# Expert rows added batch by batch inside latent attention, one region for four stages

### Which function is being tuned?

```python
x = x + 0.5 * _L0_ffn_ref(_layernorm(x), ...)
x = x + _L0_attn_ref(_layernorm(x), ...)
x = x + 0.5 * _L0_ffn_ref(_layernorm(x), ...)
x = x + 0.5 * _L1_ffn_ref(_layernorm(x), ...)
x = x + _L1_attn_ref(_layernorm(x), ...)
x = x + 0.5 * _L1_ffn_ref(_layernorm(x), ...)
```

```python
qc = rms_norm(x @ wq_down, q_norm_w)
q_nope, q_pe = (qc @ wq_up), (qc @ wq_rope)
kvc = rms_norm(x @ wkv_down, kv_norm_w)
k_rope = apply_rope(x @ wk_rope)
scores = einsum(q, k) * scale
probs = softmax(scores + causal_mask)
out = einsum(probs, v).reshape(bs, seq_len, H * DV) @ wo
```

### Which lines change?

- **One region.** `nc.Block()` is opened once, in `program`, and handed to all stages; their semaphores come from the outer context. The meetings of all engines between stages are gone. The latent stage's VectorE waits for `la.kept` (26 copies) ahead of its first statistics.
- **Rows of the experts.** `m1` no longer adds its 16 tiles nor takes their statistics. In the latent stage SP loads the result rows into four buffers in piece 3 of `arena`; VectorE adds tiles 0 to 3 ahead of the heads (`add_rows`), and the others at the ends of the heads in `ADD_AT`. `first_rows(b)` makes statistics, scales and normalised rows of one batch: batch 0 ahead of the heads, batch b+1 at s = 5. When all tiles are added, SP loads piece 3 again (2 MB), and `m2` waits for nine loads instead of eight.
- **The order in a step.** On TensorE the side unit now stands ahead of the turning, on ScalarE its copy ahead of the copy of the turned probabilities. The units move: O to s = 2 to 5, X to 6 and 7, D to 8 and 9, norms to 10, rope to 11, qT to 13, K to 14 and 15. The first scores of a batch wait for its second K copy.
- **The last products.** Of tiles 0 and 1 the first six of eight pairs are multiplied at step 63, those of tiles 2 and 3 at step 64; pairs 7 and 8 follow behind the last values, and `out_done` comes after the second and the fourth tile.

```diff
-    X_AT, O_AT, D_AT, Q_AT, K_AT = (1, 2), (3, 4, 5, 6), (7, 8), 12, (13, 14)
-    LN_AT, STATS_AT, SCALES_AT, XD_AT, NORMS_AT, ROPE_AT = 0, 6, 7, 8, 9, 10
+    X_AT, O_AT, D_AT, Q_AT, K_AT = (6, 7), (2, 3, 4, 5), (8, 9), 13, (14, 15)
+    LN_AT, STATS_AT, SCALES_AT, XD_AT, NORMS_AT, ROPE_AT = 5, 6, 7, 8, 10, 11
+    NP, ADD_AT = 4, {0: 4, 1: 5, 2: 6, 3: 7, 6: 8, 8: 9, 11: 10, 14: 11, 17: 12, 20: 13, 24: 14, 28: 15}
+    PREPARED = H1 + PAIRS + 2
...
-        block = ctx.enter_context(nc.Block())
-        outs = [psA[:, 0:D], psA[:, 512:512 + D], psA[:, 1024:1024 + D], psP[:, 0:D]]
+        outs, OPENS = [psU[:, 0:D], psU[:, D:2 * D], psA[:, 0:D], psA[:, 512:512 + D]], (0, 2, 3)
...
             def scores(h, k):
                 if k == 0:
                     pe.wait_ge(q_ready, h + 1)
+                if k == 0 and h % H1 == 0:
+                    pe.wait_ge(u_free, u_index[("k", h // H1, 1)] + 1)
...
+            def last_product(t, lo, hi):
+                for c in range(lo, hi):
+                    ins = pe.matmul(outs[t], oT[((B - 1) * PAIRS + c) % RING][:, t * P:(t + 1) * P],
+                                    la.vo[:, c * D:(c + 1) * D], start=(c == 0 and t in OPENS), stop=(c == PAIRS - 1),
+                                    skip_group_check=True)
+                return ins
...
                 if S >= 3 and S % 2:
                     values((S - 3) // 2)
+                if side_unit(S):
+                    side(side_unit(S))
                 if 1 <= S <= HEADS:
                     turn(S - 1)
-                if side_unit(S):
-                    side(side_unit(S))
-            pe.wait_ge(o_copied, GP)
...
+                if S == HEADS - 1:
+                    pe.wait_ge(u_free, len(order))
+                    pe.wait_ge(o_copied, GP - 2)
+                    for t in (0, 1):
+                        last_product(t, 0, PAIRS - 2)
+                if S == HEADS:
+                    pe.wait_ge(exp_done, NBK * HEADS)
+                    for t in (2, 3):
+                        last_product(t, 0, PAIRS - 2)
+            for c in (PAIRS - 2, PAIRS - 1):
+                pe.wait_ge(o_copied, GP - PAIRS + c + 1)
+                for t in range(TPB):
+                    ins = last_product(t, c, c + 1)
+                    if c == PAIRS - 1 and t % 2:
+                        ins.then_inc(out_done, 1)
...
         @block.sync
         def _(sp):
-            (low, low_src), (high, high_src) = reloads
+            for t in range(TILES):
+                if t >= NP:
+                    sp.wait_ge(added, (t - NP + 1) * TOPK)
+                sp.dma_start(pk[t % NP], picked_rows(out_dram, t)).then_inc(picked[t % NP], 16)
+            (first, first_src), (low, low_src), (high, high_src) = reloads
+            sp.wait_ge(added, TILES * TOPK)
+            sp.dma_start(first, first_src).then_inc(experts_in, 16)
...
+            def add_rows(t):
+                xt = x[:, t * D:(t + 1) * D]
+                dve.wait_ge(picked[t % NP], 16 * (t // NP + 1))
+                for c in range(t * TOPK, (t + 1) * TOPK):
+                    if c % TOPK:
+                        dve.wait_ge(added, c)
+                    dve.scalar_tensor_tensor(out=xt, in0=pk[t % NP][:, c % TOPK * D:(c % TOPK + 1) * D], scalar=half_weight[:, c:c + 1],
+                                             in1=xt, op0=ALU.mult, op1=ALU.add).then_inc(added, 1)
+
+            def first_rows(b):
+                dve.wait_ge(added, (b + 1) * TPB * TOPK)
+                link(row_stats(dve, r, b))
+                scales(b, 0, TPB)
+                normal_rows(dve, x, b, mv, rstd, 0, xn, xn_ready)
...
-            layernorm(dve, r, 0, xn, xn_ready)
+            for t in range(TPB):
+                add_rows(t)
+            dve.wait_ge(la.kept, PREPARED)
+            first_rows(0)
...
+                if S in ADD_AT:
+                    add_rows(ADD_AT[S])
                 if s == LN_AT and b + 1 < B:
                     made(dve, ("x", b, 1))
-                    layernorm(dve, r, b + 1, xn, xn_ready)
+                    first_rows(b + 1)
```

More of the change, by code:

```diff
@@ L928, in moe_stage @@
                              "h_turned", "hT_ready", "y_done", "y_copied", "added"))
-        made, kept = sem("made"), sem("kept")
+        made, kept = sem("made"), latent.kept if latent is not None else None
         block_in = [sem(f"block_in{i}") for i in range(NX)]
@@ L955, in _ @@
                 sp.wait_ge(saved[n], 16 * (NBLK // NY))
[L956 to L964, removed]
-            if result is not None:
-                sp.wait_ge(result[1], 16 * TILES)
+            if result is not None:
+                out, written = result
+                for t in range(TILES + NP):
+                    if t >= NP:
+                        sp.wait_ge(added, (t - NP + 1) * TOPK)
+                    if t < TILES:
+                        sp.dma_start(pk[t % NP], picked_rows(out_dram, t)).then_inc(picked[t % NP], 16)
+                    if t >= NP:
+                        sp.dma_start(out[:, t - NP, :], x[:, (t - NP) * D:(t - NP + 1) * D]).then_inc(written, 16)
+                sp.wait_ge(written, 16 * TILES)
         @block.gpsimd
@@ L1021, in _ @@
                     dve.tensor_copy(hT[:, (m % 2) * P:(m % 2 + 1) * P], psH[m % 2][:, 0:P]).then_inc(hT_ready, 1)
-            for t in range(TILES):
+            for t in range(TILES if result is not None else 0):
                 xt = x[:, t * D:(t + 1) * D]
@@ L1163, in sem @@
         def sem(n):
-            return ctx.enter_context(nc.semaphore(f"a1_{n}"))
+            return sem_of(f"a1_{n}")
+        pk = [picks[:, i * TOPK * D:(i + 1) * TOPK * D] for i in range(NP)]
+        added, picked = sem("added"), [sem(f"picked{i}") for i in range(NP)]
         part = spare.shape[1] // 2
@@ L1345, in _ @@
                     act.copy(oT[g % RING], psO[:, :]).then_inc(o_copied, 1)
+                if side_unit(S) and side_unit(S)[0] != "o":
+                    side(side_unit(S))
                 if 1 <= S <= HEADS:
@@ L1351, in _ @@
                     act.copy(prT[h % 2][:, :], psP[:, 0:NS]).then_inc(pT_ready, 1)
-                if side_unit(S) and side_unit(S)[0] != "o":
-                    side(side_unit(S))
         @block.gpsimd
@@ L1652, in program @@
             with ExitStack() as c2:
-                la.prepare(c2, nc, a, latent_in)
+                la.prepare(c2, nc, a, latent_in, latent_kept)
                 moe("m1", placed[0], 6, la, None)
-            latent_stage(nc, r, ident, la, slot, rows_dram, placed[1], arena[:, 4 * half:], early, experts_in)
-        moe("m2", placed[1], 8, None, (xv, written))
+            latent_stage(nc, block, sem, r, ident, la, slot, rows_dram, placed[1], arena[:, 4 * half:],
+                         arena[:, 3 * half:4 * half], weight, outs_dram, [load(3)] + early, experts_in)
+        moe("m2", placed[1], 9, None, (xv, written))
 def kernel(**inputs):
```

44 lines of the change are left out of this document (19 added, 25 removed).

### Where does the old version spend its time?

The page is one execution under the profiler, slowest core; times in us unless marked ns, Lnnn a source line. Parts: engine busy times, 40 slices in busy tenths (PEclk is TensorE's granted clock), DMA queues, the critical chain, the costliest instruction groups (busy, mean ns, idle before and its releaser), DMA issues. The chain is left out here.

```text
span 1551.2 us, 20958 instructions
## 1 busy us (share of the span) xinstructions
PE 1210.9 (78%) x5960; PEld 751.5 (48%) x5960; DVE 935.9 (60%) x2666; ACT 676.7 (44%) x1706; POOL 549.6 (35%) x558
## 2 busy tenths in 40 slices
PE   4776898888976259998068888988988999299990
PEld 3432243333333148886035555644755756188870
DVE  6677576878762212323938876887698795122227
ACT  2223555565653025555025554545455443155550
POOL 2054161345643325554011211152134133355560
PEclk8786888998988569999569999999999999699995
DMA  4668074291304164454400000010000011445448
GB/s 117 99 83 226 11 106 170 42 210 35 143 26 159 47 232 162 161 164 159 147 0 1 1 1 1 1 41 14 1 21 35 1 75 37 148 158 155 160 137 274
DMA packets 80235, 145.84 MB, mean 94 GB/s; under 512 B 13869, under 2 KB 62062, under 8 KB 77310
## 3 DMA queue, kind: packets, MB, share of 16 engines
q1 hardware_dynamic: 62142, 102.31, 24.1%
q0 software_dynamic: 17408, 42.00, 7.7%
q10 hardware_dynamic: 576, 0.18, 0.0%
HBM read 81.11 MB, written 63.00 MB: 93 GB/s over the span
## 5 line engine op out<-in xcount | busy, mean ns | idle before, releaser
L138 POOL DMA_INDIRECT outs_dram<-m_ys,dest x192 | 184.7, 962 | 172.0 <-ACT m_ys L994 170.5
L1336 ACT ACTIVATE a_pr<-a_psA,a_nb 128x512 f32<-128x512 f32 (+3 forms) x256 | 132.8, 525 | 240.4 <-DVE a_nb L1453 239.9
L1014 DVE TENSOR_TENSOR m_hm<-m_psG,m_sg 128x128 f32<-128x128 f32 x192 | 56.0, 292 | 289.3 <-ACT m_sg L988 289.3
L759 DVE TENSOR_REDUCE a_mx<-a_psU 128x1 f32<-128x512 f32 x256 | 164.2, 683 | 79.0 <-PE a_psU L390 77.9
L1058 PE MATMUL m_psG<-arena,m_xgT 128*128 x768 | 205.0, 390 | 0.4 <-issue 0.2
L1392 POOL TENSOR_TENSOR a_q<-a_q,a_t 64x512 f32<-64x512 f32 x64 | 81.4, 1272 | 345.5 <-DVEq L1448 330.8
L534 ACT ACTIVATE a_P<-a_psS 128x512 f32<-128x512 f32 x256 | 143.0, 597 | 80.2 <-PE a_psS L401 78.0
L138 POOL DMA_INDIRECT rows_dram<-a_xd,slot x128 | 125.2, 978 | 121.4 <-DVE a_xd L124 58.0
L1058 PEld LDWEIGHTS m_psG<-arena,m_xgT 128*128 128x128 f32 x768 | 133.0, 193 | 15.4 <-issue 3.6
L390 PE MATMUL a_psU<-arena 96*128 96x512 bf16 x256 | 106.1, 421 | 39.5 <-DVE a_mx L759 37.8
L1049 PE MATMUL m_psX<-ident,m_xg 128*128 128x128 f32 x384 | 74.9, 279 | 71.4 <-DMA m_xg<-rows_dram 71.4
(11 more groups left out here) (248 smaller groups left out, 2203.5 us busy)
## 6 DMA issues: line engine op xcount, KB each, us to landing
m_xg<-rows_dram SPq DMA_DIRECT2D x48, 512.0 KB, 4.2
arena<-in_mo_w SPq DMA_DIRECT2D x8, 2048.0 KB, 11.1
arena<-part_dram SPq DMA_DIRECT2D x96, 128.0 KB, 6.6
rows_dram<-arena SPq DMA_DIRECT2D x12, 1024.0 KB, 12.0
m_xg<-outs_dram SPq DMA_DIRECT2D x16, 512.0 KB, 4.5
m_ys<-outs_dram SPq DMA_DIRECT2D x16, 512.0 KB, 5.0
part_dram<-a_part SPq DMA_DIRECT2D x16, 384.0 KB, 5.7
outs_dram<-m_ys,dest POOLq DMA_INDIRECT x192, 2.6
```

Source lines behind the costliest of these rows:

```text
L138: pool.indirect_dma_start(out=rows_dram, out_offset=bass.IndirectOffsetOnAxis(ap=slot[:, c:c + 1], axis=0), in_=row, in_offset=None).then_ ...
L759: dve.tensor_reduce(mx[g % 2][:, 4 * kt + qt:4 * kt + qt + 1], psU[n % 2][:, :], AX, ALU.max).then_inc(u_free, 1)
L1336: ins = act.activation(pr[S % 2][:, AT[t]:AT[t] + (t + 1) * P], psA[:, AT[t]:AT[t] + (t + 1) * P], ACT.Exp, bias=nb[S % 2][:, t:t + 1], sc ...
```

### How fast was the old version?

| | us |
|---|---|
| timed runs | 1551.38, 1559.39, 1561.47 (median 1559.39) |
| profiled execution | 1553.0 |
| its span | 1551.2 |
| mean granted clock of it | 0.882 |
| first_layer ends, first load of `m1` | 549.2 |
| first transpose of `latent_stage` | 774.9 |
| first load of `m2` | 1344.0 |

### What was expected?

VectorE was taken to bound the attention heads, with TensorE full in output heads. Terms −30.2+8.4+2.9−8.8 = −27.7 from a mean of 1556.3 gave 1529 us; the range runs from rival 1 (1509, and 2 less) to 1549.

### What happened to the run time?

Change in run time: -1.7%.

The changed kernel has a median of 1529.85 us (1521.51 to 1532.99, ten runs) against 1555.07 us before (1549.13 to 1561.47, ten runs). The ratio is 0.983, with a 95% interval of 0.980 to 0.986. Its profiled execution has a span of 1523.1 us, 28.1 under the 1551.2 of before.

| stretch | before | after | difference | predicted |
|---|---|---|---|---|
| start to the first load of `m1` | 549.2 | 543.7 | −5.5 | −3.1 |
| that load to the first row added | 181.7 | 184.4 | +2.7 | 0 |
| first row added to the first transpose | 44.1 | 13.8 | −30.3 | −30.2 |
| first transpose to the first head | 31.8 | 31.9 | 0 | 0 |
| the heads | 490.2 | 499.1 | +8.9 | +8.4 |

The account below looks back on a forecast made before the run.

Parts of the forecast that it names:

- A: Front of the attention stage: only four tiles added ahead of the heads, so the first transpose starts earlier; −30.2 us.
- C: Last output products at the end of attention: the first two tiles, which start the scatters, come later; +2.9 us.
- D: Joints between stages without a barrier: next loads go earlier, −5.7 after attention and −3.1 at the first joint; −8.8 us.
- B: Attention heads: 37.3 us more VectorE work for additions, statistics and scales, 28.9 of stalls come back; +8.4 us.
- the waiting O units: Output heads: the O unit ahead of the turning waits for VectorE's query step, 0.75 in two heads per batch; 4.5 us.
- statistics in output heads: Sixth head of batches 1 and 2: the 4.24 us of statistics fills existing gaps, 3.9 each, less 0.5.
- seven units per batch, 21 in all: Heads of batches 0 to 2: side units' copies go ahead of the probability copy, 1.25 us earlier each; 26.2 us back.
- The other failed step: Additions in the heads: only that at the fifth head of batch 1 fills an existing gap; 2.0 us.
- rival 1: Heads and end: added work sits in gaps of X, D and K heads, B is −5; 1509 to 1515 us, chance 0.15.
- The term put at nothing: First scores of a batch wait for its second K copy; costed at nothing, at most 1.25 us in three batches.
- rival 2: Heads: GpSimd falls behind with rope and stores (+9.2), additions blocked at the shared port (+10); 1538 to 1548, chance 0.13.
- Rivals 3 and 4: Heads: nothing hidden, 1562, or half clock, 1552 (chance 0.05); units ahead of the turning hold it up, 1582 (0.03).

Follow-up runs that it names:

- The four corners: Four kernels, changed kernel with all 16 additions ahead of the heads: both old, new order alone, new places alone, both new; heads 500.7, 484.1, 489.4, 483.0 us.

### Why the prediction came out, and which of its steps did not

The time, 1529 forecast and 1529.85 measured, and the signs of all four parts were right. Parts A, C and D came out by their mechanisms. Part B did not: what it gave back was forecast 10.8 us too large and what it charged 8.7 too large, and that the two nearly cancel is luck. Two of the prediction's own signs show it: VectorE's busy time in the heads was to rise by 37 and rose by 28.9, its standing was to fall to 42 and fell to 50.6.

- **A, the front (−30.2 forecast, −30.3 measured): right**, with all its terms. What it left out is that it needs the single region: with a meeting of the engines the front would have given back 24.5.
- **B, the heads (+8.4 forecast, +8.9 measured).** The four corners allow it to be split: from 490.2 to 500.7 by statistics and scales in the old places and the old order (+10.5; 12.7 forecast, a little high), from 500.7 to 483.0 by order and places (−17.7), from 483.0 to 499.1 by the additions (+16.1). For the second, the prediction had 26.2 back for copies, 4.5 lost to the waiting O units, 6.8 back for statistics in output heads: −28.5. The 4.5 is confirmed (4.9), and that the statistics mostly hide is seen, since the head at s = 5 of batch 2 takes 12.07 with 5.6 us of VectorE's work in it, and that of batch 3, without it, 10.45. The step that failed is "seven units per batch, 21 in all, get their copy 1.25 us earlier, ahead of the probability copy: 26.2 back". It assumed that each unit stops VectorE for the whole time of the copy. Measured with the additions in the heads, the 21 units gave 11.1. The four corners say the same along one way through them: the new places gave 11.3 first, where 6.8 was forecast, and then the order 6.4, which is 11.3 for the 21 units less the 4.9 that the O units cost in the other pair. In the old places the order gave 16.6 with all 33 units. So the places had already taken part of the waits that the prediction credited to the order.
- The other failed step is that, of the twelve additions, only the one in an output head is hidden (2.0). Measured, three are, 6.3 us (8.2 with the difference between executions): besides that one, an X head and a D head, which stay short of work, took theirs for nothing. That was rival 1's mechanism, and it is what made up for the copies. Together 28.5−17.7 = 10.8 too much given back, against 2.2 and 6.5 too much charged. Another 1.6 comes from a sum that doesn't close: the stalls counted, 39.7 and 32.5, make 72.2 and not 70.6, since batch 3 has 9.3 of them and 10.8 was taken for its output heads.
- The term put at nothing, the first scores' wait for the second K copy, did stay there: VectorE waited 1.40, 0.91 and 1.40 us for the first scores of batches 1 to 3, where it had been 2.29, 2.23 and 1.65.
- **C, the end (+2.9 forecast, +2.4 measured): right in kind.** The path goes through the first two tiles, which come later, and the earlier end of the whole buys nothing. The pieces were priced a little high, and the sum writes the same moment once as 1314.5 and once as 1314.7.
- **D, the joints (−8.8 forecast, −8.9 measured): right** where it looked, and blind for the third joint.
- **The rivals.** GpSimd's late queue (rival 2) did not appear: the rotation and three stores at s = 11 leave that head of batches 1 and 2 at 6.33 us, and the two behind it at 5.8 to 5.9 (one with its addition 7.80). Its other half is the port. Where one addition met the rotation, it was slower:

```profile
870.50 2.34 DVE L1447 SCALAR_TENSOR_TENSOR x<-arena,weight,x 128x256 f32<-128x256 f32 x4
...
870.60 0.68 POOL L1394 TENSOR_TENSOR a_ra<-a_dn,la_ksin 128x128 f32<-128x128 f32 x1 [0.18 <-POOL a_kn L1393]
```

Four additions took 2.34 instead of 2.04, and GpSimd's step 0.68 instead of the 0.46 of the same line elsewhere. The Trainium skill, "SBUF — State Buffer", section "Who interferes with whom", calls the port pair that VectorE and GpSimd share an exclusive lock, and says that a VectorE instruction with two SBUF inputs contends with a GpSimd instruction that reads SBUF. This trace agrees that the two slow one another, but not that one waits out the other: the additions and the last four steps of the rotation, 2.04 and 1.76 us where they run alone, were done together in 2.62 us (870.50 to 873.12). The loss to the additions is 0.3 us once, not the 10 us that I had set for twelve tiles. The divisions meet GpSimd less than before: of 256, 70 ran beside an addition, product or copy of GpSimd before and 52 after, and they took 98.0 us instead of 101.1 in the heads.

Rivals 3 and 4 fall with the runs: the heads of batch 0 with additions took 7.8 to 9.3 us, none the 11.8 of half clock (7.81 in one at a granted clock of 0.58, the stretch from 823.77 above, and 7.82 at 0.50 without the addition), and the units ahead of the turning cost 4.9 us in all, for O only.

### What carries over to other kernels?

A wait that one edit removes may be the same that another edit beside it removes: before adding their gains, ask of each which wait it leaves, and try the corners. Work that must move into a loop costs little or nothing where another engine sets the pace, and the place for it is read from the busy time of single iterations, not from the mean. In a tail that ends in a chain, begin with what starts the chain; finishing everything else earlier can even delay it.

### What was not expected of the hardware?

A meeting of all engines cost 5.8 us in the middle of the changed kernel, where before it had been hidden by VectorE's additions (0.3 us between them and the next stage). And the same instructions in the same order at the end of attention ran at a granted clock of 0.58 in one kernel (values 4.07 us) and not in the kernel before (2.37), after the same waits of 1.3 us for two copies: 1.7 us by the clock alone.
